# Softplus with one branch, spread output weights without masks, and the scan's input products in sixteen pieces

## What was changed

- Softplus: the logs were `ln(1 + exp(-|z|))` with `relu(z)` added by VectorE; now ScalarE takes `relu(2 - z)`, its `exp(-.)`, and `ln(1 + e^2 * .)`, and VectorE adds nothing. The scratch `relh` is gone.
- ScalarE adds the clamp's centre with one more copy after the tanh, so that the input product is a plain product and the decays need no bias.
- C is projected twice, each time with the other half of its weights zero, and kept as two columns a step in a ring of 256 steps; the windows are written by four copies of 32 partitions x 16 steps x 2 columns, in place of eight of 128 partitions x 16 scaled by a mask.
- VectorE's input products are 16 instructions of 128 x 32 elements in place of two of 128 x 256, and the norm's product is two in place of one. All stand ahead of the sum over the partitions, in place of behind it, and the input products begin nine steps earlier.

```diff
-            for table, pieces, lo_, hi_ in ((sum_at, 1, 4 * h - 8, 4 * h - 6), (input_at, 2, 4 * h - 5, 4 * h - 3), (norm_at, 1, 4 * h - 2, 4 * h)):
-                lo_, hi_ = max(lo_ * BLK + 3, BLK + 2), max(hi_ * BLK, 2 * BLK)
+            for table, pieces, lo_, hi_ in ((input_at, PIECES, (4 * h - 6) * BLK + 10, (4 * h - 4) * BLK), (norm_at, 2, (4 * h - 2) * BLK, (4 * h - 1) * BLK)):
...
-                g.tensor_tensor(cs[:, blk % 2], ccols, sv[:, half * BLK:(half + 1) * BLK, 1], ALU.mult).then_inc(cs_ready, 1)
+                g.tensor_tensor(cs[:, blk % 2], ccols, sv[:, half * BLK:(half + 1) * BLK, 1:2].broadcast_to([P, BLK, DH]), ALU.mult)\
+                    .then_inc(cs_ready, 1)
...
-            def add_all_logs(h):
-
-                dve.wait_ge(sp_half, h + 1)
-                v.tensor_tensor(stage[:, h % 2, 0, :], stage[:, h % 2, 0, :], relh, ALU.add).then_inc(sp_ready, 4)
-
-            def half_scan_input(h, k):
-
-                dve.wait_ge(th_ready, h + 1)
-                dve.wait_ge(x_ps, 4 * h - 4)
-                v.scalar_tensor_tensor(stage[:, h % 2, 1, :].rearrange("p (t b k) -> p k b t", b=NB, k=DH)[:, k],
-                                       stage[:, h % 2, 0, :].rearrange("p (k b t) -> p k b t", b=NB, k=DH)[:, k],
-                                       DT_C / DT_K, source(h)[:, k], ALU.add, ALU.mult).then_inc(du_ready, 2)
+            def input_piece(h, c):
+
+                k, b, t0 = c // 8, c // 2 % 4, c % 2 * (HALF // 2)
+                if c == 0:
+                    dve.wait_ge(th_ready, h + 1)
+                    dve.wait_ge(x_ps, 4 * h - 4)
+                v.tensor_tensor(stage[:, h % 2, 1, :].rearrange("p (t b k) -> p k b t", b=NB, k=DH)[:, k, b, span(t0, HALF // 2)],
+                                stage[:, h % 2, 0, :].rearrange("p (k b t) -> p k b t", b=NB, k=DH)[:, k, b, span(t0, HALF // 2)],
+                                source(h)[:, k, b, span(t0, HALF // 2)], ALU.mult).then_inc(du_ready, 1)
...
                     v.tensor_tensor_reduce(out=junk[:, 1, :], in0=vv, in1=vv, scale=1.0 / CLAMP ** 2, scalar=0.0,
                                            op0=ALU.mult, op1=ALU.add, accum_out=ac[:, 0:1]).then_inc(ac_ready, 1)
+                    if step in input_at:
+                        input_piece(*input_at[step])
+                    elif step in norm_at:
+                        norm_of_input(*norm_at[step])
 
                     dve.wait_ge(ac_ready, now)
                     v.tensor_reduce(out=terms[:, slot, 0:2], in_=ac.unsqueeze(2).broadcast_to([P, 2, 32]), axis=AX.X, op=ALU.add,
                                     apply_transpose=True).then_inc(T_ready, 1)
 
-                    if step in sum_at:
-                        add_all_logs(sum_at[step][0])
-                    elif step in input_at:
-                        half_scan_input(*input_at[step])
-                    elif step in norm_at:
-                        norm_of_input(norm_at[step][0])
-
...
                 for k in range(DH):
-                    a.activation(relh[:, k * HALF * NB:(k + 1) * HALF * NB], ps[bank][:, k * HALF * NB:(k + 1) * HALF * NB],
-                                 ACT.Relu, bias=bdt_sb[:, k:k + 1])
                     last = a.activation(flat[:, k * HALF * NB:(k + 1) * HALF * NB], ps[bank][:, k * HALF * NB:(k + 1) * HALF * NB],
-                                        ACT.Abs, bias=bdt_sb[:, k:k + 1])
+                                        ACT.Relu, bias=bdt_sb[:, k:k + 1], scale=-1.0)
...
-                a.activation(flat, flat, ACT.Ln, bias=1.0).then_inc(sp_half, 1)
+                a.activation(flat, flat, ACT.Ln, bias=1.0, scale=math.exp(Z_TOP)).then_inc(sp_half, 1)
 
             def soft_clamp(h):
-                act.wait_ge(sp_ready, 4 * (h + 1))
+                act.wait_ge(sp_half, h + 1)
                 a.activation(stage[:, h % 2, 0, :], stage[:, h % 2, 0, :], ACT.Tanh, bias=dtbias[:, :],
-                             scale=SHARP / (DT_R + 1e-8)).then_inc(th_ready, 1)
+                             scale=SHARP / (DT_R + 1e-8)).then_inc(th_raw, 1)
+                act.wait_ge(th_raw, h + 1)
+                a.activation(stage[:, h % 2, 0, :], stage[:, h % 2, 0, :], ACT.Copy, bias=DT_C / DT_K).then_inc(th_ready, 1)
...
-                for c in range(NG):
-                    last = a.activation(win[:, :, QUAD - 1, c], cs[:, n % 2], ACT.Copy, scale=winmask[:, c:c + 1])
+                for b in range(NB):
+                    last = a.activation(win[32 * b:32 * b + 32, :, QUAD - 1, DH * b:DH * (b + 1)], cs[32 * b:32 * b + 32, n % 2], ACT.Copy)
...
-                for w, sbw in enumerate((wb_sb, wc_sb)):
+                for w, sbw in enumerate((wb_sb, wc_sb[:, 0], wc_sb[:, 1])):
```

More of the change, by code:

```diff
@@ L14 @@
+import math
 from contextlib import ExitStack
@@ L44 @@
 DT_K = DT_R / SHARP
+Z_TOP = 2.0
 HALVES = NT // HALF
@@ L48 @@
 PREP_BANKS = (4, 5)
-CONSTS = 20
+CONSTS = 17
+PIECES = 16
+CRING = 4 * HALF
 def build(nc, x, wdtT, bdt, wb, wc, a_log, dpar, w_g, c_fc, c_proj, out):
@@ L75, in build @@
         bsum = sb("bsum", [P, P])
-        winmask = sb("winmask", [P, 8])
         zeros = sb("zeros", [P, 2 * D])
@@ L82, in build @@
         a16 = sb("a16", [P, DH * NS])
-        a16c = sb("a16c", [P, DH * NS])
         be = sb("be", [P, NT, 2])
-        ccol = sb("ccol", [P, BLK + NT])
+        ccol = sb("ccol", [P, CRING, DH])
         mv = sb("mv", [P, TILES, 2])
@@ L122, in build @@
         sv = take(RING * 2).rearrange("p (t w) -> p t w", w=2)
-        cs = take(2 * BLK).rearrange("p (f t) -> p f t", f=2)
+        cs = take(2 * BLK * DH).rearrange("p (f t k) -> p f t k", f=2, k=DH)
         terms = take(RING * 4).rearrange("p (t w) -> p t w", w=4)
@@ L127, in build @@
         wb_sb = take(DH * 32).rearrange("p (k m) -> p k m", k=DH)
-        wc_sb = take(DH * 32).rearrange("p (k m) -> p k m", k=DH)
+        wc_sb = take(2 * DH * 32).rearrange("p (v k m) -> p v k m", v=2, k=DH)
         bdt_sb = take(DH)
@@ L137, in build @@
         xch = gflat[:, 0:2 * DH * NB * P].rearrange("p (f k b t) -> p f k b t", f=2, k=DH, b=NB)
-        relh = gflat[:, 2 * DH * NB * P:2 * DH * NB * P + SD]
         sqh = gflat[:, 2 * DH * NB * P + SD:2 * DH * NB * P + 2 * SD].rearrange("p (k b t) -> p k b t", k=DH, b=NB)
@@ L215, in build @@
         sp_half = sem("sp_half")
-        sp_ready = sem("sp_ready")
+        th_raw = sem("th_raw")
         th_ready = sem("th_ready")
@@ L228, in build @@
         wg_zero = sem("wg_zero")
+        wc_zero = sem("wc_zero")
         lgt_ps = sem("lgt_ps")
@@ L327, in build @@
         delayed = sorted(k + 1 for k in at_step)
-        sum_at, input_at, norm_at = {}, {}, {}
+        input_at, norm_at = {}, {}
         for h in range(2, HALVES):
-            for table, pieces, lo_, hi_ in ((sum_at, 1, 4 * h - 8, 4 * h - 6), (input_at, 2, 4 * h - 5, 4 * h - 3), (norm_at, 1, 4 * h - 2, 4 * h)):
-                lo_, hi_ = max(lo_ * BLK + 3, BLK + 2), max(hi_ * BLK, 2 * BLK)
-                free_ = [k for k in delayed if lo_ <= k < hi_ and k not in sum_at and k not in input_at and k not in norm_at]
-                spare = [k for k in range(lo_, hi_) if k not in free_ and k not in sum_at and k not in input_at and k not in norm_at]
+            for table, pieces, lo_, hi_ in ((input_at, PIECES, (4 * h - 6) * BLK + 10, (4 * h - 4) * BLK), (norm_at, 2, (4 * h - 2) * BLK, (4 * h - 1) * BLK)):
+                free_ = [k for k in delayed if lo_ <= k < hi_ and k not in input_at and k not in norm_at]
+                spare = [k for k in range(lo_, hi_) if k not in free_ and k not in input_at and k not in norm_at]
                 chosen = sorted((free_ + spare)[:pieces])
@@ L413, in _ @@
                     if i >= 3:
-                        sp.wait_ge(du_ready, 4 * 2 * (i - 1))
+                        sp.wait_ge(du_ready, PIECES * 2 * (i - 1))
                     if i >= 2:
@@ L453, in made @@
                 ins.then_inc(consts, 1)
+            g.memset(wc_sb, 0.0).then_inc(wc_zero, 1)
             g.memset(wg_sb, 0.0).then_inc(wg_zero, 1)
@@ L460, in _ @@
             made(g.memset(bsum[:, :], 0.5))
-            made(g.memset(winmask[:, :], 1.0))
             made(g.memset(neghalf[:, :], -0.5))
@@ L465, in _ @@
             made(g.memset(keepm, 1.0))
-            made(g.memset(ccol[:, 0:BLK], 0.0))
+            made(g.memset(ccol[:, CRING - BLK:CRING, :], 0.0))
             made(g.iota(iom_i, pattern=[[1, NE], [0, JT]], base=-NE, channel_multiplier=0))
@@ L477, in _ @@
                                  pattern=[[-32, NB], [0, 32]], channel_multiplier=1))
-            made(g.affine_select(out=winmask[:, :], in_=winmask[:, :], compare_op=ALU.is_ge, fill=0.0, base=0,
-                                 pattern=[[-NS, NG]], channel_multiplier=1))
             made(g.affine_select(out=lows, in_=lows, compare_op=ALU.is_gt, fill=0.0, base=0,
@@ L485, in _ @@
                                  pattern=[[32, NB], [0, 32]], channel_multiplier=-1))
```

(75 more changed lines are left out.)

## The computation

```python
def softplus_scan(xn, Wdt, bdt, WB, WC, A_log, Dp):      # xn: layernorm of x, (4, 1024, 256)
    dt = soft_clamp(softplus(xn @ Wdt.T + bdt), 0.001, 0.1, 0.5)
    B, C = xn @ WB.T, xn @ WC.T                          # 16 states
    A = -exp(soft_clamp(A_log, -5, 5, 0.5))
    dA = exp(soft_clamp(dt[..., None] * A, -8, 8, 0.5))
    dB = dt[..., None] * B[:, :, None, :]
    def step(h, inp):                                    # 1024 steps, one after the other
        dAt, dBt, xt, Ct = inp
        h = dAt * h + dBt * xt[..., None]
        h_norm = sqrt(sum(h * h, axis=(1, 2)))
        h = h * minimum(20.0 / (h_norm + 1e-8), 1.0)
        return h, einsum('bdn,bn->bd', h, Ct) + Dp * xt
    ...
def reference(...):
    xn = layernorm(x)
    s = softplus_scan(xn, ...)
    g = silu(top2_of_8_experts(xn, w_g, c_fc, c_proj))   # 1280 slots an expert, 256 -> 1024 -> 256
    return x + s * g
```

## The kernel as it stood

| | |
|---|---|
| median of 3 runs | 1683.99 us (1681.5 to 1685.56) |
| the profiled execution | 1690.5 us, its span 1688.7 us |
| VectorE busy | 1545.5 us, 92% of the span |
| TensorE busy | 1289.5 us, 76% |
| ScalarE busy | 1234.6 us, 73% |
| GpSimd busy | 769.4 us, 46% |

### Profiler output for the unedited kernel

How to read it: one execution, slowest core, us unless ns; L and a number is a source line. 1 busy time by engine, 2 the same in 40 slices (tenths; PEclk the granted TensorE clock), 3 DMA queues, 4 the chain that set the end, 5 groups by cost and what they waited for, 6 DMA issues and landing times.

```text
span 1688.7 us, 33889 instructions
## 1 busy us (share of the span) xinstructions
PE 1289.5 (76%) x9372; PEld 1126.0 (67%) x9372; DVE 1545.5 (92%) x9446; ACT 1234.6 (73%) x3184; POOL 769.4 (46%) x1255
## 2 busy tenths in 40 slices
PE   5565444578989888898979998898989798845661
PEld 4454343467878777787967787787878688744551
DVE  8688888999999989999999999999999999987788
ACT  5887556486888768878787787889787777947451
POOL 5156666533434333333433434343434434468852
PEclk9776776689999999998989999899999999967885
DMA  9911111300111020002002002011200100012245
GB/s 322 319 58 49 43 37 39 100 15 23 41 53 36 23 73 22 30 30 73 23 21 85 16 23 79 17 42 29 66 17 30 65 30 17 17 38 74 71 128 202
DMA packets 84814, 104.52 MB, mean 62 GB/s; under 512 B 7440, under 2 KB 75664, under 8 KB 84624
## 3 DMA queue, kind: packets, MB, share of 16 engines
q1 hardware_dynamic: 76848, 85.47, 15.6%
q0 software_dynamic: 6144, 16.79, 3.1%
q10 hardware_dynamic: 1632, 0.09, 0.1%
HBM read 56.45 MB, written 45.88 MB: 61 GB/s over the span
## 4 chain that ended last, share of the span: by engine, by line
PE 48%; ACT 17%; DVE 16%; POOL 9%; issue 7%; DMA 2%; POOLq 0%; SPq 0%; ACTq 0%; DVEq 0%
PE ps L1222 13%; PE ps L1206 13%; PE ps L1194 8%; ACT arena L857 5%; PE ps L1188 5%; POOL arena L519 4%; DVE arena L731 3%; POOL xg L499 3%; PE ps L1156 3%; PE ps L1172 2%; DVE arena L702 2%; DVE arena L708 2%; ACT arena L851 2%; DVE arena L720 2%; DVE arena L716 2%
## 5 line engine op out<-in xcount | busy, mean ns | idle before, releaser
L519 POOL TENSOR_TENSOR arena<-arena,neghalf 128x1 f32<-128x1 f32 x1025 | 591.1, 577 | 854.3 <-DVE arena L705 787.4
L731 DVE SCALAR_TENSOR_TENSOR arena<-arena 128x128 f32<-128x128 f32 x1024 | 361.9, 353 | 51.3 <-POOL arena L519 51.2
L1194 PE MATMUL ps<-arena,pick 128*128 128x128 f32 x2048 | 303.5, 295 | 58.2 <-ACT arena L964 33.1
L1206 PE MATMUL ps<-arena,wf 128*128 128x256 f32 x1280 | 313.5, 397 | 21.5 <-ACT arena L977 9.9
L1194 PEld LDWEIGHTS ps<-arena,pick 128*128 128x128 f32 x2048 | 280.3, 211 | 72.5 <-ACT arena L964 59.5
L716 DVE CUSTOM_DVE_ANT_0 arena<-arena 128x128 f32<-128x128 f32 x1024 | 295.0, 288 | 28.7 <-ACT arena L964 15.5
L964 ACT ACTIVATE arena<-ps,arena 128x128 f32<-128x128 f32 x1024 | 292.0, 376 | 29.5 <-PE ps L1194 29.5
L1222 PE MATMUL ps<-wp,arena 128*128 128x256 f32 x1280 | 296.7, 386 | 3.7 <-ACT arena L977 3.7
L708 DVE CUSTOM_DVE_ANT_0 arena<-arena 128x128 f32<-128x128 f32 x1024 | 299.1, 292 | 0.0
L702 DVE TENSOR_TENSOR arena<-arena 128x128 f32<-128x128 f32 x1024 | 291.0, 284 | 0.0
L1206 PEld LDWEIGHTS ps<-arena,wf 128*128 128x128 f32 x1280 | 247.5, 200 | 55.7 <-ACT arena L977 10.7
(11 more groups left out here) (151 smaller groups left out, 1269.1 us busy)
## 6 DMA issues: line engine op xcount, KB each, us to landing
xg<-zeros SPq DMA_DIRECT2D x10, 1024.0 KB, 10.8
xrow<-xg SPq DMA_DIRECT2D x40, 256.0 KB, 2.7
yg<-arena SPq DMA_DIRECT2D x40, 256.0 KB, 2.2
arena<-in_x SPq DMA_DIRECT2D x16, 512.0 KB, 8.9
wf<-in_c_fc SPq DMA_DIRECT2D x8, 1024.0 KB, 5.1
wp<-in_c_proj SPq DMA_DIRECT2D x8, 1024.0 KB, 5.9
ys<-arena SPq DMA_DIRECT2D x66, 64.0 KB, 1.5
xnd<-arena SPq DMA_DIRECT2D x8, 512.0 KB, 5.5
```

What stands on the lines that cost most here:

```text
L519: g.tensor_tensor(sv[:, slot, 1:2], mx, neghalf[:, 0:1], ALU.pow).then_inc(s_ready, 1)
L731: v.scalar_tensor_tensor(hr[:, slot, :], vv, sv[:, before, 1:2], ur[:, slot, :], ALU.mult, ALU.add)\
L1194: last = t.matmul(ps[2][:, j * P:(j + 1) * P], pick[:, q * QUAD + j, :], xin, start=True, stop=True)
L1206: last = t.matmul(ps[4 + j % 2][:, c * TS:(c + 1) * TS], wf[:, k, (2 * j + c) * P:(2 * j + c + 1) * P], xt[:, k, :], start=k == 0, stop=k ...
```

## Measured

Change in run time: -1.7%.

| | before | after |
|---|---|---|
| median | 1684.78 us (1681.5 to 1688.61, 4 runs) | 1656.32 us (1656.0 to 1656.77, 4 runs) |
| the profiled execution | 1690.5 us | 1656.01 us |
| its span | 1688.7 us | 1654.3 us |

The ratio is 0.983, with a 95% interval of 0.9809 to 0.9852: 28.5 us faster.

What follows compares the result with a forecast made beforehand. The prediction took VectorE as the limit through most of the scan. It summed 4 us from VectorE, 5 us from shrinking waits and 1 us from the preparation to 10 us, giving 1674 us, with 1660 to 1687 us as the range.

Steps and rivals of the forecast that it cites:

- ScalarE's relief: Scan: window copies save ScalarE about 50 us in all; of VectorE's 23 us of waits, 5 us were taken as gain.
- VectorE is the limit through most of the scan: Between 400 and 1400 us VectorE is busy 953.56 of 1000 us, so its extra instructions mainly set the change's time.
- It isn't the limit, so only the 23 us of waits can shrink; I take 5 us: ScalarE in the scan: VectorE's waits, 14.4 us for ScalarE's inputs and 8.6 us for TensorE's output, shrink by 5 us.
- ScalarE's load: Eight window copies of 317 ns become four, about 0.8 us a block, 50 us in all; softplus about balances its added copy.
- VectorE's old side work, one addition and two products a half, costs 22.5 us: Scan, before: 14 additions at 0.57 us plus 28 products at 0.52 us from start to start, about 22.5 us.
- A piece (a product of 32 columns) ahead of the partition sum costs 0.07 us: Scan, VectorE: about 0.11 us from start to start, partly filling the sum's gap, leaves 0.07 us; 16 us for 224.
- VectorE's part gains 4 us net: Scan: about 22.5 us of old side work, against 16 us for pieces and 2 us for additional norm pieces.
- The risk that the first piece waits for ScalarE's clamp: Slower case, some halves: the first piece, nine steps earlier, waits about 1 us, adding 5 us; slower overall had chance 0.14.
- 1697 us: Slower case: 18 us for pieces at 0.15 us and 5 us for clamp waits added; about 1690 us less ScalarE's relief.
- The preparation gains 1 us: Preparation: loses VectorE's additions and a little of ScalarE's work, 1 us gained.

## Afterwards

### Why the prediction was wrong: ScalarE's relief was worth four times what it was given

The main cause of the 28.5 us is ScalarE's smaller load: with that load put back alone the kernel took 1679.75 us, 23.4 us more than after. VectorE then waited again for what ScalarE and TensorE deliver: 29.4 us ahead of the second reduced product of a step, where the kernel after waits 8.6 us and the kernel before 28.3 us. The change has two parts, and four kernels form a square of them:

| | VectorE's side work as before | as after |
|---|---|---|
| ScalarE's load as before | 1685.6 us (the kernel before) | 1679.75 us |
| ScalarE's load as after | 1665.6 us | 1656.3 us (the kernel after) |

ScalarE's part is worth 20.0 us with the old side work of VectorE and 23.4 us with the new; VectorE's is worth 5.9 us with the old load of ScalarE and 9.3 us with the new. The load was put back as a zero bias column on the tanh and four more window copies a block of 16 steps, 70 of the 79 us of busy time that the change took away. VectorE's side work was put back as an addition and two products of 256 columns for each half of 64 steps, behind the partition sum. The kernel before differs from its two neighbours in the table by a little more than the part named, by the last 9 us of ScalarE's load and by a tanh of ScalarE that depends on VectorE's addition among others. So 5.9 and 20.0 us include such rests; 23.4 and 9.3 us don't.

Point by point:

- **VectorE is the limit through most of the scan, so the time of the change is mainly that of its own instructions.** The first half is right as an average, and the second doesn't follow. From 400 to 1400 us VectorE was busy for 953.56 of 1000 us, and after the change for 970.48. Of the 46 us idle before, 23 us are waits of up to 3.1 us each, where ScalarE or TensorE fall behind; the other 23 us are the 35 ns ahead of each partition sum, over 665 steps.
- **The step that failed: "It isn't the limit, so only the 23 us of waits can shrink; I take 5 us".** The bound was about right, and 5 us the wrong share of it, given without a reason. VectorE's waits ahead of the second product were 28.3 us over the whole scan. With ScalarE relieved and VectorE's work as before they fell to nothing, and the time by 20.0 us.
- **ScalarE's load was counted too low as well.** The forecast had 50 us from the window copies, which came out as 52 us (111.0 to 58.9), and nothing from the tanh. Dropping its bias column made each of the 512 tanh 96 ns shorter (609 to 513 ns), 48 us. The list of changes says that the decays need no bias; the forecast put no price on it.
- **VectorE's old side work, one addition and two products a half, costs 22.5 us.** Roughly right: the steps that carried an addition were longer by 0.56 us and those with a product by 0.39 us, where 0.57 and 0.52 us had been taken, so 14 x 0.56 + 28 x 0.39, about 19 us.
- **A piece (a product of 32 columns) ahead of the partition sum costs 0.07 us.** Too high: it costs nothing that shows. The sum starts 0.12 us after the start of the accumulator's read in any case, and a product of 32 columns fits. A further 772 such products, one in each step that had none, moved the median by 1.4 us. Products of 256 columns in that place cost 0.27 us each; pieces behind the sum cost 0.05 to 0.06 us each.
- **VectorE's part gains 4 us net.** The direction held, for another reason than the one given: the pieces cost nothing, so all of the 19 us left the steps, and 5.9 to 9.3 us of them were measured as time. The rest isn't lost to any instruction: a quicker VectorE comes sooner to what ScalarE and TensorE have not finished. With the new ScalarE and VectorE's old side work the waits ahead of the second product were 0, with the new side work 8.6 us, and 3.8 us more ahead of pieces. The same was seen with the pieces put behind the sum (11 us of longer steps, 3.8 us of time) and with two large products (7.6 us, 3.8 us), though 3.8 us is not far above the 1 or 2 us that these medians leave open.
- **The risk that the first piece waits for ScalarE's clamp.** It came, small: 3.8 us in two waits. The sum of this risk took ScalarE's relief off 1697 us, although the 1674 us it was built on had counted that relief already.
- **The preparation gains 1 us.** It didn't: the first step began at 70.1 us before and at 70.9 us after.

The Trainium skill, "VectorE: DVE Perf Modes", section "The TRN2 errata — SBUF-src ops pay a fixed extra latency per instruction", advises tiles of 512 elements or more so that the fixed part is spread. By that rule sixteen pieces lose against two large products. Here the sixteen didn't lose: 1656.3 against 1660.15 us (1657.92 to 1663.22). A step with a piece is no longer than a bare one and a step with a large product is longer by 0.27 us, because a piece stands in a gap that passes anyway. Outside such a gap, behind the sum, each piece did pay its own cost, 0.05 to 0.06 us.

What stays open: whether ScalarE's window copies count more than the same load elsewhere because they stand at the head of a block. Put back alone they cost 13.2 us, with runs from 1662.71 to 1672.16 us. The tanh's bias column was not put back alone.

### What to carry to other kernels

An engine that is busy for 95% of a stretch can still wait for its suppliers, here for half of the rest, and relief of a supplier can win most of that. Read the limiting engine's waits as the bound. Here the relief of 79 us was larger than the waits of 28 us, and 20 to 23 us were won; with 28 of the 70 us of load put back, 13 us were lost again. The gains of two engines needn't add: measure each part with the other as before and as after. Look for fixed gaps between dependent instructions of the limiting engine, cut side work to the size that fits, and put it there; and count each per-partition operand of a short activation, since leaving one out here saved a sixth of its time.

### What the runs showed of the hardware that I had not expected

- Between an accumulator's read and the partition sum that needs it lie 0.12 us from start to start, of which 35 ns show as idle. A product of 128 x 32 took its place without moving the sum.
- What a product of 128 x 32 costs on VectorE depends on its neighbours: 0 us ahead of the sum, 0.05 to 0.06 us behind it, where the state update then starts 0.07 us after the piece.
- The record of a product of 128 x 256 is 0.62 us long, and it lengthened the step by 0.27 us ahead of the sum; in the form that adds and multiplies, behind the sum, 0.64 us and 0.39 us. The length of a record is not its price.
- A bias column of zeros costs ScalarE as much as the one with values: 610 and 609 ns, and 513 ns without, for 128 x 256.
